# From expert sums to attention queries: steps of one batch, and half of them inside the attention loop

**Trace summary.** One profiled execution on the slowest core, in us unless ns is written; L12 is line 12 of the kernel. 1 busy time (PEld: TensorE's weight loads), 2 busy tenths in 40 slices (PEclk: granted clock), 3 DMA queues, 4 the chain that ended last, 5 costly groups with the idle time before them and its releaser, 6 DMA issues.

```text
span 525.2 us, 7305 instructions
## 1 busy us (share of the span) xinstructions
PE 396.9 (76%) x2252; PEld 268.2 (51%) x2252; DVE 296.9 (57%) x810; ACT 187.2 (36%) x376; POOL 173.6 (33%) x249
## 2 busy tenths in 40 slices
PE   2332699489989899852067788888988899999980
PEld 1220567368767687741034444544766465555660
DVE  3999359634555441778785577853877322222243
ACT  1762665514423332111336646455331112112110
POOL 9432543565545404775243502032005000000032
PEclk9999999879999999995556999999889999999995
DMA  7907900045544557532700030110902011111014
GB/s 231 318 33 215 293 3 2 20 119 143 143 129 120 118 114 247 162 103 71 284 36 1 6 156 1 32 32 13 308 1 94 17 40 41 57 45 40 31 51 130
DMA packets 46758, 52.54 MB, mean 100 GB/s; under 512 B 5017, under 2 KB 41633, under 8 KB 46722
## 3 DMA queue, kind: packets, MB, share of 16 engines
q1 hardware_dynamic: 42162, 39.62, 23.3%
q0 software_dynamic: 4560, 12.46, 9.8%
HBM read 38.83 MB, written 13.24 MB: 99 GB/s over the span
## 4 chain that ended last, share of the span: by engine, by line
PE 52%; DVE 27%; issue 6%; DMA 5%; POOL 5%; ACT 4%; POOLq 0%; DVEq 0%
PE ps L2048 10%; PE ps L1581 9%; PE ps L1787 8%; PE ps L1803 5%; PE ps L2067 5%; DVE mx L1380 4%; PE ps L1596 3%; PE ps L1938 3%; PE ps L1597 2%; PE ps L1598 2%; DVE X L1258 2%; DVE X L1236 1%; PE ps L1696 1%; PE ps L1712 1%; ACT XN L716 1%
## 5 line engine op out<-in xcount | busy, mean ns | idle before, releaser
L641 POOL DMA_INDIRECT x<-tokens,src_i x47 | 45.2, 963 | 41.4 <-PE ps L1581 36.2
L2048 PE MATMUL ps<-WG,xtT 128*128 x120 | 56.4, 593 | 0.5 <-ACT xtT L958 0.5
L1787 PE MATMUL ps<-W,x0T 128*128 x188 | 51.1, 396 | 1.7 <-issue 1.7
L1380 DVE TENSOR_REDUCE mx<-ps 128x4 f32<-128x1024 f32 x32 | 38.5, 1220 | 19.5 <-PE ps L1895 19.4
L694 POOL DMA_INDIRECT XN<-expert_out,slot_i x8 | 7.9, 988 | 105.5 <-DMA expert_out<-yt 103.4
L1787 PEld LDWEIGHTS ps<-W,x0T 128*128 128x128 f32 x188 | 37.1, 199 | 7.4 <-issue 2.1
L1548 DVE TENSOR_TENSOR ht<-QC,ps 128x512 f32<-128x512 f32 x15 | 10.3, 687 | 54.1 <-ACT QC L967 54.1
L922 ACT ACTIVATE PT<-ps 128x1024 f32<-128x1024 f32 x32 | 32.7, 1026 | 22.8 <-PE ps L1917 22.7
L650 POOL DMA_INDIRECT y<-expert_out,slot_i x32 | 31.5, 983 | 27.6 <-DMA expert_out<-y 18.1
L1317 DVE COPY h0T<-ps 128x128 f32<-128x128 f32 x47 | 13.7, 291 | 42.3 <-PE ps L1581 42.3
L1938 PE MATMUL ps<-PT,V 128*32 128x256 f32 x256 | 34.5, 389 | 2.4 <-DVE X L1423 1.2
(11 more groups left out here) (312 smaller groups left out, 877.6 us busy)
## 6 DMA issues: line engine op xcount, KB each, us to landing
WG<-in_L_ffn_gate_up_proj SPq DMA_DIRECT2D x8, 1024.0 KB, 7.0
W<-in_L_ffn_we SPq DMA_DIRECT2D x48, 128.0 KB, 3.2
expert_out<-y SPq DMA_DIRECT2D x47, 128.0 KB, 2.5
WD<-in_L_ffn_down_proj SPq DMA_DIRECT2D x8, 512.0 KB, 7.6
dispatched<-QXT SPq DMA_DIRECT2D x1, 1920.0 KB, 7.7
xt<-dispatched SPq DMA_DIRECT2D x15, 128.0 KB, 2.2
expert_out<-yt SPq DMA_DIRECT2D x15, 128.0 KB, 1.7
CX<-in_ctx SPq DMA_DIRECT2D x1, 1024.0 KB, 5.6
```

The source lines that it names most:

```text
L641: nc.gpsimd.indirect_dma_start(out=x0[i % XBUF][:], out_offset=None, in_=xn_d.ap(), in_offset=bass.IndirectOffsetOnAxis(ap=src0_i[:, i:i + ...
L1380: nc.vector.tensor_reduce(mx[:, c2, 4 * q:4 * q + 4].rearrange("p (i two) -> p two i", two=2), ps[:, bank:bank + 2, :].rearrange("p a (i m ...
L1787: ins = nc.tensor.matmul(ps[:, i % 2, 0:2 * P], x0T[i % 2][:, k, :], W0[:, e, k, :], start=(k == 0), stop=(k == KC - 1))
L2048: ins = nc.tensor.matmul(ps[:, 2 * (i % 2) + half, :], xtT[i % 2][:, k, :], WG[:, e, k, half * I1:(half + 1) * I1], start=(k == 0), stop=( ...
```

**Timings so far.**

| | before |
|---|---|
| median of 3 runs (all of them) | 534.09 us (528.68 to 535.93) |
| profiled execution: its time, its span | 526.91 us, 525.2 us |
| TensorE, share of the span busy | 76% |
| VectorE | 57% |
| ScalarE | 36% |
| GpSimd | 33% |
| chain that ended last, by engine | TensorE 52%, VectorE 27%, issue 6%, DMA 5%, GpSimd 5%, ScalarE 4% |
| granted TensorE clock, mean | 0.92 of full speed |

**Computes.**

```python
# layer 0, mixture of experts, on layernorm(x)
probs = softmax(xt @ w_router); top_w, top_i = top_k(probs, 4); top_w /= sum(top_w)
moe_out = sum over the 4 experts of top_w * ((silu(xt @ we1) * (xt @ we3)) @ we2)
shared = (silu(xt @ ws1) * (xt @ ws3)) @ ws2
x = x + tanh(g_ffn[0]) * (shared / 5 + moe_out * 4 / 5)
# layer 1, cross attention, on layernorm(x)
def qdq(a):                       # int8, one scale for each token or output channel
    s = maximum(max(abs(a), -1) / 127, 1e-8)
    return clip(round(a / s), -127, 127) * s
q = qdq(layernorm(x)) @ qdq(wq).T + bq
k, v = split(ctx @ wkv.T + bkv)
o = softmax(q @ k.T / sqrt(16)) @ v          # 4 batches, 16 heads
x = x + tanh(g_xattn[1]) * (qdq(o) @ qdq(wp).T + bp)
# then layer 1's mixture of experts (8 experts, top 1)
```

**Patch.** Norms, quantisation and query products go by pairs of chunks, one batch at a time, where they went by halves. The sums, norms and queries of the last two batches move into the attention loop: those of batch 2 into its first batch, those of batch 3 into its second. GpSimd's gathers, query parts and output biases are interleaved accordingly. Within the loop the plain scores and their maxima go by halves through one PSUM bank, where they took two banks; the other bank carries the transposes and products of the queries. The six first expert loads of layer 1 and two of its shared units start when all sums are done; two of the experts and the units started at the end of layer 0's tiles. On TensorE the transposes of wq and wp and the spread of the int8 scales stand before two of the shared units, and `down_pair(7)` after the first query products. In the tile loop of layer 0 the load of an expert's number stands one place earlier. Cut to its core, with two names that are new to the kernel: `scored` counts the maxima by halves, and `stored0` counts stores.

```diff
-            sp.wait_ge(s_d0, TILES0)
-            for e in range(2):
+            sp.wait_ge(s_moe, C)
+            for e in range(6):
                 load_expert1(e)
             for u in range(U0S, U0S + 2):
                 sp.wait_ge(s_wlo, u - 1)
                 load_unit(u)
-            sp.wait_ge(s_moe, C)
-            for e in range(2, 6):
-                load_expert1(e)
             sp.wait_ge(s_qtr, C)
...
-                pool.wait_ge(s_y0st[i], 16 * ((TILES0 + YBUF - 1 - i) // YBUF))
-            for c in range(C):
+                pool.wait_ge(s_y0st[i], stored0(i))
+            def gathers(c):
+
                 for k in range(TOPK0):
                     q = c * TOPK0 + k
                     nc.gpsimd.indirect_dma_start(out=y4[:, c, k, :], out_offset=None, in_=yd0.ap(),
                                                  in_offset=bass.IndirectOffsetOnAxis(ap=slot4_i[:, q:q + 1], axis=0))\
                         .then_inc(s_yg[c], 16)
 
-            def query_bias(c):
-                pool.wait_ge(s_qscale, c + 1)
-                nc.gpsimd.tensor_tensor(W3[:, c, :], W3[:, c, :], bq_b[:], ALU.add).then_inc(s_qbias, 1)
-
-            def query_low(c):
-
-                pool.wait_ge(s_qhi, c + 1)
-                qv = W3[:, c, :].rearrange("p (h d) -> p h d", h=NH)
-                for g in (2, 3):
-                    ins = nc.gpsimd.tensor_tensor(QS[c % 2][:, :, g, :], qv, QS[c % 2][:, :, 0, :], ALU.subtract)
-                ins.then_inc(s_qst, 1)
-
+            def query_parts(p):
+
+                cs = range(p * CB, (p + 1) * CB)
+                for c in cs:
+                    pool.wait_ge(s_qscale, c + 1)
+                    nc.gpsimd.tensor_tensor(W3[:, c, :], W3[:, c, :], bq_b[:], ALU.add).then_inc(s_qbias, 1)
+                for c in cs:
+                    pool.wait_ge(s_qhi, c + 1)
+                    qv = W3[:, c, :].rearrange("p (h d) -> p h d", h=NH)
+                    for g in (2, 3):
+                        ins = nc.gpsimd.tensor_tensor(QS[c % 2][:, :, g, :], qv, QS[c % 2][:, :, 0, :], ALU.subtract)
+                    ins.then_inc(s_qst, 1)
+
+            def out_bias(p):
+
+                pool.wait_ge(s_x3q, p + 1)
+                for c in range(p * CB, (p + 1) * CB):
+                    ins = nc.gpsimd.tensor_tensor(X[:, c, :], X[:, c, :], bp_b[:], ALU.add)
+                ins.then_inc(s_xbias, 1)
+
+            for c in range(HC):
+                gathers(c)
             pool.wait_ge(s_swr, 1)
-            query_bias(0)
-            query_bias(1)
-            for c in range(C):
-                query_low(c)
-                if c + 2 < C:
-                    query_bias(c + 2)
-
-            pool.wait_ge(s_x3q, 2)
-            for c in range(C):
-                ins = nc.gpsimd.tensor_tensor(X[:, c, :], X[:, c, :], bp_b[:], ALU.add)
-            ins.then_inc(s_xbias, 1)
+            query_parts(0)
+            gathers(4)
+            gathers(5)
+            query_parts(1)
+            gathers(6)
+            gathers(7)
+            out_bias(0)
+            out_bias(1)
+            for p in (2, 3):
+                query_parts(p)
+                out_bias(p)
...
-            norm_half(4, range(HC))
-            copy_out("xn3_q", 0, QXT[:, :, 0:HALF], kc_view(HALF), BF16)
-            norm_half(5, range(HC, C))
+            def queries_in(p):
+
+                act.wait_ge(s_x3t, p + 1)
+                bank = 6 if p < 2 else 1
+                nc.scalar.copy(QXT[:, :, p * S:(p + 1) * S], kc_view(S)(ps[:, bank, :].bitcast(BF16))).then_inc(s_x3c, 1)
+
+            norm_half(4, range(CB))
+            hidden_silu(6)
+            hidden_silu(7)
+            queries_in(0)
             queries_high(0)
             queries_high(1)
             queries_out(0)
+            queries_out(1)
+            norm_half(5, range(CB, 2 * CB))
+            queries_in(1)
             queries_high(2)
-            queries_out(1)
             queries_high(3)
-            copy_out("xn3_q", 1, QXT[:, :, HALF:T], kc_view(HALF), BF16)
             queries_out(2)
-            queries_high(4)
+            queries_out(3)
...
-                    if b == 0 and r in HEADS_AT:
-                        queries_out(HEADS_AT[r])
-                        if HEADS_AT[r] + 2 < C:
-                            queries_high(HEADS_AT[r] + 2)
+                    if b and b + 1 < B and r == 0:
+                        queries_out((b + 1) * CB + 1)
+                    if b + 2 < B:
+                        p = b + 2
+                        if r == 3:
+                            norm_half(4 + p, range(p * CB, (p + 1) * CB))
+                        if r == 4:
+                            queries_in(p)
+                        if r == 6:
+                            queries_high(p * CB)
+                            queries_high(p * CB + 1)
+                        if r == 7:
+                            queries_out(p * CB)
...
+            def pair_stats(p):
+
+                dve.wait_ge(s_moe, (p + 1) * CB)
+                norm_stats(p * CB, (p + 1) * CB).then_inc(s_lnst, 1)
+
+            def quant_pair(p):
+
+                c = slice(p * CB, (p + 1) * CB)
+                dve.wait_ge(s_xnA, 4 + p)
+                int8_scales(sx[:, c], rx[:, c], XN[:, c])
+                quant_int8(QC[:, c], XN[:, c], W3[:, c], rx[:, c]).then_inc(s_x3q, 1)
+
+            def query_scale(p):
+
+                dve.wait_ge(s_qmm, p + 1)
+                bank = 7 if p < 2 else 1
+                for i in range(CB):
+                    c = p * CB + i
+                    nc.vector.scalar_tensor_tensor(W3[:, c, :], ps[:, bank, i * D:(i + 1) * D], sx[:, c:c + 1], swq_b[:],
+                                                   ALU.mult, ALU.mult).then_inc(s_qscale, 1)
+
             hidden(2)
             hidden(3)
+            int8_spread()
             experts_out(0)
             combine(3)
             hidden(4)
             hidden(5)
             experts_out(1)
-            int8_spread()
+            pair_stats(0)
+            hidden(6)
+            quant_pair(0)
+            combine(5)
+            hidden(7)
+            query_scale(0)
             experts_out(2)
-            combine(5)
-            hidden(6)
-            hidden(7)
             experts_out(3)
-            dve.wait_ge(s_moe, HC)
-            norm_stats(0, HC).then_inc(s_lnst, 1)
-
-            def quant_half(h):
-                c = slice(h * HC, (h + 1) * HC)
-                dve.wait_ge(s_xnA, 4 + h)
-                int8_scales(sx[:, c], rx[:, c], XN[:, c])
-                quant_int8(QC[:, c], XN[:, c], W3[:, c], rx[:, c]).then_inc(s_x3q, 1)
-
-            def query_scale(c):
-                dve.wait_ge(s_qmm, c + 1)
-                nc.vector.scalar_tensor_tensor(W3[:, c, :], ps[:, 4 + c % 2, 0:D], sx[:, c:c + 1], swq_b[:],
-                                               ALU.mult, ALU.mult).then_inc(s_qscale, 1)
-
-            experts_out(4)
-            quant_half(0)
+            pair_stats(1)
             combine(7)
-            experts_out(5)
-            for c in range(HC):
-                query_scale(c)
-            experts_out(6)
-            experts_out(7)
-            dve.wait_ge(s_comb, combined(N0 - 1))
-            dve.wait_ge(s_moe, C)
-            norm_stats(HC, C).then_inc(s_lnst, 1)
-            quant_half(1)
 
             SR = CB * NH // 4
 
-            def score_max(b, r):
-                n = b * SR + r
+            def score_max(b, r, j=None):
+
                 c2, q = r // (NH // 4), r % (NH // 4)
-                bank = 2 * (r % 2) if b == 0 else 0
-                dve.wait_ge(s_smm, n + 1)
-                nc.vector.tensor_reduce(mx[:, c2, 4 * q:4 * q + 4].rearrange("p (i two) -> p two i", two=2),
-                                        ps[:, bank:bank + 2, :].rearrange("p a (i m) -> p a i m", i=2),
-                                        AX.X, ALU.max).then_inc(s_smax, 1)
+                dve.wait_ge(s_smm, scored(b, r, j))
+                m = mx[:, c2, 4 * q:4 * q + 4].rearrange("p (i two) -> p two i", two=2)
+                if j is None:
+                    o = ps[:, 2 * (r % 2):2 * (r % 2) + 2, :].rearrange("p a (i m) -> p a i m", i=2)
+                else:
+                    m, o = m[:, j, :], ps[:, 0, :].rearrange("p (i m) -> p i m", i=2)
+                nc.vector.tensor_reduce(m, o, AX.X, ALU.max).then_inc(s_smax, 1)
 
             def max_operand(b):
 
-                dve.wait_ge(s_smax, (b + 1) * SR)
+                dve.wait_ge(s_smax, scored(b, SR - 1, 1 if b else None))
                 for c2 in range(CB):
                     for a in range(2):
                         ins = nc.vector.tensor_scalar(MS[:, c2, a, 0, :], mx[:, c2, :], -1.0, None, ALU.mult)
@@ -1415,7 +1446,7 @@
                     quant_int8(QC[:, c], XN[:, c], qtmp[:], ro[:, c]).then_inc(s_oq, 1)
                 if part == 2:
                     dve.wait_ge(s_omm, b + 1)
-                    dve.wait_ge(s_xbias, 1)
```

(169 more changed lines are left out.)

**Predicted.** Bound by a relay of engines waiting in order between the last expert tile and first softmax; 24 us won less 16 lost in the loop gives 8, plus 2 to 3 more: 523 us, range 508 to 535.

**After the run.** Slower: a run takes 3.0% more time than it did.

The changed kernel takes 546.91 us (median of four runs, 545.86 to 547.24); the kernel before took 532.77 us beside it (528.68 to 535.93). The ratio is 1.030, with a 95% interval of 1.025 to 1.035: slower by 3%.

A forecast was written before the change was run, and what follows sets the result against it.

The forecast's parts named there:

- moved work: Attention loop: each of its first two batches takes 11 us of VectorE work; 4 us estimated for the first, 11 for the second.
- halved maxima add about 1 us: Attention loop: splitting the row maxima into halves was put at about 1 us of VectorE work a batch.
- The way to the other side: Attention loop: VectorE and TensorE in lockstep over one score bank stall another 16 us, giving 540 us; slower had chance 0.07.
- the likeliest case: Attention loop: it gets 16 us of work back, 4 in the first batch, 11 in the second, 1 in the third.
- two scalings of VectorE: Loop's first two batches: query scalings were put at 1 us of each batch's 11 us of VectorE work.
- The gain ahead of the loop: First gather to first row maxima: loop opens near 256 us instead of 279.6, about 24 us earlier; clear gathers, weight transposes 2 to 3 more.
- Later weight loads: Weight loads moved later were said to have slack and to keep transfers clear while the first gathers land.

**Why the prediction was wrong.**

**The main cause.** The kernel became 14 us slower because the plain scores in the attention loop go by halves through one bank, with the second half behind the values. Put alone into the kernel before, that made the loop 27.1 us longer (114.1 us against 87.0) and the time 556.95 us; taken out of the changed kernel once its loop queries were left out, it shortened the loop by 26.2 us (127.4 to 101.2) and the time from 539.44 to 512.25 us. The loop's growth of 50.3 us falls into 26.2 us for the halves, 14.2 us for the sums, norms and quantisation and 9.9 us for the queries. As differences between kernels changed step by step these three must add up; the independent check is the 27.1 us of the halves in the old order. Without the price of the halves the changed kernel would take some 520 us (an estimate: 546.91 less the 27.2 us between the two kernels without loop queries; no run shows it, since the queries need the second bank), close to the 523 us foretold; but that would owe something to luck: 8.0 us won by a line outside the sum would stand against 9 us more of moved work, both told below.

**The step that failed** was "halved maxima add about 1 us" a batch, at most 3 us for the loop's three batches that make scores, where the halves cost 26.2. It priced the halves as work, by two shorter instructions in the place of one, and as work that price is fair: in the kernel before with halves in a bank each and both halves ahead of the values, the loop took 88.4 us, 1.4 more than unsplit. What it left out is what a single bank forces on two engines that each go in order. TensorE may not write the second half before VectorE has read the first (12.0 us: a loop of 114.1 us with one bank, 102.1 with two, the second half behind the values in both). And a second half that stands behind the values holds back the second maxima and all of VectorE's work behind them (13.7 us, with two banks: 102.1 us behind the values, 88.4 ahead of them). The Trainium skill, in "Perfetto Trace Analysis", section Optimizing Tensor Performance (Matmuls), says that independent groups of matmuls should rotate through different PSUM banks, so that one group is read out while the next is made. These runs agree with the 12.0 us, and add that rotating alone left 15.1.

**The way to the other side was named and priced too low.** The prediction put a lockstep over one score bank as its strongest rival, with 16 us more of stalls and 540 us. The mechanism was the right one; the loop grew by 50.3 us where the likeliest case had 16, so even the rival's 32 was short. The rival had no chance of its own: its 540 us would still have counted as within 2%, and the chance of 0.07 stood for anything slower by more than that. The sign to weigh was in the profile: in the second batch VectorE was busy 8.57 of 10 us and TensorE 8.48, so neither had room to wait for the other once more for each head pair.

**The moved work was sized low where it crosses engines.** The sums, norms and quantisation were near their estimate: without the queries and with whole scores the first two batches grew by 5.3 and 8.9 us, 14.2 us together, against 4 and 11 foreseen with the query scalings in them. The queries were counted as two scalings of VectorE, 1 us a batch, and cost 9.9 us in all, 3.8 of it in the third batch, which holds only the last chunk's turn. That the reason is their way from engine to engine (transposes, products, biases, turns) is argued and not shown; no run took the steps apart. In all the moved work cost 24.1 us where 15 were foreseen.

**The gain ahead of the loop was right in its mechanism.** The first batches go alone: the first norm runs on ScalarE from 215.9 us for two chunks, where it ran from 235.0 for four, and from the end of the expert tiles to the first row maxima the changed kernel takes 21.6 us less, where 24 and then 2 to 3 were foreseen. It opened the loop at 249.6 us and not at 256 because of a line that the prediction passed over: the expert's number loaded one place earlier. Put alone into the kernel before, that line ended the expert tiles 8.0 us earlier and took the time from 532.82 to 522.52 us. So the 30 us won ahead of the loop, against 26 to 27 foreseen, came in part by luck, from a term that was not in the sum. No run took the rest of that gain apart.

**Later weight loads cost nothing behind the loop**, as foreseen: from the last copy of sums in the loop to the end, 158.2 us against 158.6.

**The clock** fell where TensorE waited more. In the loop's first three batches the granted clock was 0.87, 1.00 and 1.00 before, and 0.69, 0.81 and 0.74 after, so products on the chain ran at the 1.2 GHz level for part of it: eight products of the values took 1.86 us at some places and 0.99 us at others. The Trainium skill, in "TensorE: Matmul & The Clock Gate", section "A second HAM failure mode: psum-queue depth-cycling", tells of a kernel whose short idle times between groups of matmuls let the clock swing between its two levels; the trace agrees. How much of the 26 us is waiting itself and how much is the slower clock behind it was not separated by any run, but the traces bound it. In the kernel before with the halves alone put in, TensorE was busy 72.2 us in the first three batches, where the same products took 55.9 us before, so by this measure longer products are at most 16 of the 27 us. And the fourth batch, which makes no plain scores, took 21.4 us against 19.3, at a granted clock of 0.88 against 1.00 and with nearly the same work, so about 2 us of the 27 go with the clock.

**What to carry to other kernels.**

Price a split by the waits it adds and not by the instructions: a second pass through the same bank is one more turn between producer and consumer in each step, and it lands on whatever else both engines have to do in order. Look also at where the second half stands in the producer's program: behind other work it cost 13.7 us here even with a bank of its own. When a buffer is given up to make room for moved work, count what its loss does to the loop it came from; here the bank went to the queries, and the halves that this led to cost 26 us, beside 9.9 us for the queries themselves. Before trusting an expected gain that ends at the loop's start, follow a batch with as little moved work as possible, since it shows a change of structure nearly by itself.

**What the runs showed of the hardware.**

Where a register load (here of the expert's number) stands in TensorE's program matters. Behind the transposes and just ahead of the down products, it left 7.1 us of issue idle ahead of 90 weight loads; one place earlier all idle there was 0.3 us, and the loop over 47 tiles ended 8 us sooner.

VectorE's sums took longer beside GpSimd's vector work. From the chain of the changed kernel, two sums of the same shape, and GpSimd's timeline beside the second:

```profile
253.53 0.49 DVE X L1266
...
257.50 0.93 DVE X L1266
```

```profile
257.35 3.38 POOL L676 TENSOR_TENSOR X<-X,bp_b 128x256 f32<-128x256 f32 x4
```

While GpSimd issued gathers a sum took 0.49 us; while it added the output bias, the sum that began beside it took 0.93 us, and the three behind it 0.83 to 0.85 us, about as long as one of GpSimd's four additions (3.38 us in all). In the changed kernel without the loop's queries and with whole scores, one sum that began at 257.49 us took 3.33 us; there GpSimd's four additions began at 257.78 us and took 2.76 us. Both engines worked on X there, and no run varied one of them alone, so the cause is not shown.
